# The 106 tail rows of each LSTM step copied one by one by SyncE instead of gathered by GpSimd

### Which function is being tuned?

```
h = maximum(layernorm(x), 0)                 # 6250 x 128
seq = h[dst].reshape(6250, 32, 128)          # 32 neighbours of each node
for t in 32 steps:                           # state h, c of 6250 x 128
    gates = seq[:, t] @ w_ih.T + h @ w_hh.T + b_ih + b_hh     # i, f, g, o
    c = sigmoid(f) * c + sigmoid(i) * tanh(g)
    h = sigmoid(o) * tanh(c)
out = x + h @ w_lin.T + b_lin
```

### Which lines change?

VectorE multiplies the tail's indices of all steps by 2048, which makes them byte addresses in the table, and SyncE stores them in DRAM. For each step but the first, SyncE loads that step's addresses into one partition, reads them into registers 16 at a time, and issues one DMA for each of the 106 rows into `tail_rows`. GpSimd gathers the tail of the first step only. The indices of the second step load with the inputs instead of after the table's last store, and the loads of later steps no longer wait for the use of the tail two steps back.

```diff
+LOADED = 16
+    ROW = gates * 4
+    tail_starts = nc.dram_tensor("tail_starts", (n_steps, P), I32, kind="Internal").ap()
+        tail_idx = sb("tail_idx", [n_steps, P], I32)
+        row_starts = sb("row_starts", [1, 2, P], I32)
...
+            sp.dma_start(step_idx[:, 1, :], steps[1:2, :, :].rearrange("a p n -> p (a n)")).then_inc(idx_loaded[1], 16)
+            sp.dma_start(tail_idx[:, :], tail_steps).then_inc(tail_idx_loaded, 16)
...
+            sp.wait_ge(tail_idx_scaled, 1)
+            sp.dma_start(tail_starts, tail_idx[:, :]).then_inc(tail_starts_stored, 16)
+            sp.wait_ge(tail_starts_stored, 16)
+
+            def load_starts(t, s):
+
+                sp.dma_start(row_starts[:, s, :], tail_starts[bass.ds(t, 1), :]).then_inc(row_starts_loaded[s], 16)
+
+            load_starts(1, 1)
+            for k in range(4):
+                sp.wait_ge(table_stored[k], 16 * len(range(k, n_tiles, 4)))
+            table_bytes = table.bitcast(U8).rearrange("(a n) b -> a (n b)", a=1)
+
+            def copy_tail(i, s):
+
+                t = 2 * i + s
+                if not (isinstance(i, int) and t == n_steps - 1):
+                    load_starts(t + 1, 1 - s)
+                sp.wait_ge(row_starts_loaded[s], 16 * (i + s))
+                sp.sem_inc(tails_cleared, 1)
+
+                wait_from_one(sp, tail_used, t - 1)
+                sp.sem_inc(tails_cleared, 1)
+                for r0 in range(0, tail, LOADED):
+                    r1 = min(r0 + LOADED, tail)
+                    _, starts = nc.values_load_multi_w_load_instructions(
+                        row_starts[:, s, r0:r1], engines=[mybir.EngineType.SP],
+                        min_val=0, max_val=(n_nodes - 1) * ROW,
+                        skip_runtime_bounds_check_because="the DMA itself checks the address of the row")
+                    for r, start in zip(range(r0, r1), starts):
+                        sp.dma_start(tail_rows[r:r + 1, s, :].bitcast(U8), table_bytes[:, bass.ds(start, ROW)]
+                                     ).then_inc(tail_landed[s], 16)
+
             def load_steps(i):
                 for s in range(2):
                     if isinstance(i, int) and i == 0 and s == 0:
                         continue
 
                     wait_from_one(sp, rows_used, sched.full(i, sched.width * s) - sched.full_width)
-                    wait_from_one(sp, tail_used, 2 * i + s - 1)
-                    sp.dma_start(step_idx[:, s, :], steps[bass.ds(2 * i + s, 1), :, :].rearrange("a p n -> p (a n)")
-                                 ).then_inc(idx_loaded[s], 16)
+                    if isinstance(i, int) and 2 * i + s == 2:
+                        wait_from_one(sp, tail_used, 1)
+                    if not (isinstance(i, int) and i == 0):
+                        sp.dma_start(step_idx[:, s, :], steps[bass.ds(2 * i + s, 1), :, :].rearrange("a p n -> p (a n)")
+                                     ).then_inc(idx_loaded[s], 16)
+                    copy_tail(i, s)
...
+                    if sched.is_tail(k) and not sched.first_step(i, k):
+                        continue
                     if sched.is_tail(k):
 
-                        wait_from_one(pool, tail_used, 2 * i + s - 1)
-                        pool.sem_inc(gathers_cleared, 1)
                         pool.indirect_dma_start(
                             tail_rows[:, s, :], None, table,
                             bass.IndirectOffsetOnAxis(
                                 ap=step_idx[:, s, full_tiles:full_tiles + 1].bitcast(U32), axis=0),
-                        ).then_inc(tail_landed[s], 16)
+                        ).then_inc(first_tail_landed, 16)
                         continue
...
                     if is_tail:
-                        pe.wait_ge(tail_landed[s], 16 * (i + 1))
+                        if first_step:
+                            pe.wait_ge(first_tail_landed, 16)
+                        else:
+                            pe.wait_ge(tail_landed[s], 16 * tail * (i + s))
...
+            dve.wait_ge(tail_idx_loaded, 16)
+            nc.vector.tensor_scalar(tail_idx[:, :], tail_idx[:, :], ROW, None, ALU.mult).then_inc(tail_idx_scaled, 1)
...
+        "tail_steps": np.ascontiguousarray(steps[:, :, -1]),
```

More of the change, by code:

```diff
@@ L9 @@
 U32 = mybir.dt.uint32
+U8 = mybir.dt.uint8
 ALU = mybir.AluOpType
@@ L68, in following, with lstm_gnn @@
         return None if isinstance(i, int) and i == self.passes - 1 else (i + 1, 0)
-def lstm_gnn(nc, x, steps, w_ih_t, w_hh_t, b_ih, b_hh, w_lin_t, b_lin, out):
+def lstm_gnn(nc, x, steps, tail_steps, w_ih_t, w_hh_t, b_ih, b_hh, w_lin_t, b_lin, out):
     n_nodes, dim = x.shape
@@ L192, in lstm_gnn @@
         tail_used = sem("tail_used")
+        first_tail_landed = sem("first_tail_landed")
+        tail_idx_loaded = sem("tail_idx_loaded")
+        tail_idx_scaled = sem("tail_idx_scaled")
+        tail_starts_stored = sem("tail_starts_stored")
+        row_starts_loaded = [sem(f"row_starts_loaded{s}") for s in range(2)]
+        tails_cleared = sem("tails_cleared")
         gathers_cleared = sem("gathers_cleared")
```

### Where does the old version spend its time?

How to read it: one execution, slowest core, us unless ns; L and a number is a source line. 1 busy time by engine, 2 the same in 40 slices (tenths; PEclk the granted TensorE clock), 3 DMA queues, 4 the chain that set the end, 5 groups by cost and what they waited for, 6 DMA issues and landing times.

```text
span 2012.7 us, 34361 instructions
## 1 busy us (share of the span) xinstructions
PE 1909.2 (95%) x11166; PEld 1533.4 (76%) x11166; DVE 1375.7 (68%) x2408; ACT 1443.9 (72%) x2549; POOL 1487.2 (74%) x1574
## 2 busy tenths in 40 slices
PE   7899999999999999999999999999999999999998
PEld 2367888888887777777777777777777777777787
DVE  7787767677676666666666666666666666666665
ACT  4676777777777777777777777777777777777765
POOL 6577777777777777777777777777777777777774
PEclk9999999999999999999999999999999999999999
DMA  8666777777777777777777677776777677777776
GB/s 256 208 200 199 212 211 209 210 210 210 210 210 210 209 209 211 210 210 210 209 209 210 210 210 209 209 210 210 210 210 209 210 209 210 210 210 209 210 223 179
DMA packets 148011, 422.71 MB, mean 210 GB/s; under 512 B 30793, under 2 KB 43422, under 8 KB 147978
## 3 DMA queue, kind: packets, MB, share of 16 engines
q0 software_dynamic: 123136, 401.70, 67.3%
q1 hardware_dynamic: 24692, 20.34, 3.1%
q10 hardware_dynamic: 150, 0.27, 0.0%
HBM read 406.20 MB, written 16.00 MB: 210 GB/s over the span
## 4 chain that ended last, share of the span: by engine, by line
POOL 46%; issue 20%; DVE 12%; PE 10%; ACT 7%; DMA 3%; POOLq 1%; DVEq 0%; ACTq 0%; SPq 0%
POOL rows L333 46%; DVE cell L806 3%; PE ps L463 3%; ACT cell L567 3%; DVE input_part L791 3%; DVE h_lo L825 3%; ACT ps L561 3%; DMA rows<-gate_table,step_idx 3%; PE ps L357 1%; PE ps L475 1%; PE ps L476 1%; PE ps L477 1%; POOL tail_rows L318 1%; DVE ps L799 1%; ACT tanh_c L596 1%
## 5 line engine op out<-in xcount | busy, mean ns | idle before, releaser
L333 POOL DMA_INDIRECT rows<-gate_table,step_idx x1488 | 1410.4, 948 | 458.6 <-issue 435.3
L463 PEld LDWEIGHTS ps<-ident,rows 128*128 128x128 f32 x5952 | 674.7, 141 | 244.2 <-issue 150.8
L463 PE MATMUL ps<-ident,rows 128*128 128x128 f32 x5952 | 793.0, 275 | 66.9 <-DMA rows<-gate_table,step_idx 54.4
L561 ACT ACTIVATE ps<-ps,bias_cols 128x512 f32<-128x512 f32 (+1 forms) x1235 | 766.8, 636 | 97.0 <-PE ps L477 83.6
L475 PE MATMUL ps<-h_hi,w_hh_hi 128*128 128x512 f32 x1488 | 653.5, 439 | 0.0
L476 PE MATMUL ps<-h_lo,w_hh_hi 128*128 128x512 f32 x1488 | 588.8, 396 | 0.0
L477 PE MATMUL ps<-h_hi,w_hh_lo 128*128 128x512 f32 x1488 | 586.2, 394 | 0.0
L596 ACT ACTIVATE tanh_c<-cell 128x512 f32<-128x512 f32 (+1 forms) x416 | 252.1, 606 | 407.1 <-DVE cell L806 406.6
L820 DVE TENSOR_TENSOR ps<-ps,tanh_c 128x512 f32<-128x512 f32 x372 | 260.2, 699 | 275.4 <-ACT tanh_c L596 275.4
L799 DVE TENSOR_TENSOR ps<-ps,cell 128x512 f32<-128x512 f32 (+1 forms) x403 | 268.4, 666 | 197.5 <-ACT ps L561 197.5
L477 PEld LDWEIGHTS ps<-h_hi,w_hh_lo 128*128 128x128 f32 x1488 | 279.7, 188 | 69.1
(11 more groups left out here) (56 smaller groups left out, 391.4 us busy)
## 6 DMA issues: line engine op xcount, KB each, us to landing
rows<-gate_table,step_idx POOLq DMA_INDIRECT x1488, 3.6
gate_table<-rows SPq DMA_DIRECT2D x48, 256.0 KB
out<-x_sb SPq DMA_DIRECT2D x12, 256.0 KB
x_sb<-x SPq DMA_DIRECT2D x3, 768.0 KB, 9.1
step_idx<-steps SPq DMA_DIRECT2D x32, 24.5 KB, 2.9
rows<-x,step_idx POOLq DMA_INDIRECT x48, 3.0
x_sb<-x SPq DMA_DIRECT2D x1, 512.0 KB, 5.7
tail_rows<-gate_table,step_idx POOLq DMA_INDIRECT x32, 3.6
```

The source lines that it names most:

```text
L333: pool.indirect_dma_start(rows[:, slot, j, :], None, table, bass.IndirectOffsetOnAxis(ap=step_idx[:, s, g * TPG + j:g * TPG + j + 1].bitca ...
L463: last = nc.tensor.matmul(ps[:, base + q, j * P:j * P + m], src[:, q * hid:(q + 1) * hid], ident[0:m, 0:m], start=(j == 0), stop=first_ste ...
L561: return nc.scalar.activation(bank, bank, ACT.Sigmoid, bias=bias_cols[:, q:q + 1])
```

### How fast was the old version?

| what | value |
|---|---|
| time, median of 3 | 2012.62 us (2010.75 to 2012.9) |
| the profiled execution: its time, its span | 2014.56 us, 2012.7 us |
| TensorE (PE) busy | 1909.2 us, 95% |
| GpSimd (POOL) busy, without the issuing between its instructions | 1487.2 us, 74% |
| ScalarE (ACT) busy | 1443.9 us, 72% |
| VectorE (DVE) busy | 1375.7 us, 68% |
| DMA engines, share of the span, gathers' queue / SyncE's queue | 67.3% / 3.1% |
| the chain that ended last, by engine | POOL 46%, issue 20%, DVE 12%, PE 10%, ACT 7% |

### What was predicted before the run?

The prediction took GpSimd's gathers, one every 1.25 us, to bound the kernel: 2012.6 - 38.8 for 31 gathers + 2 for small packets gives about 1976 us, range 1968 to 2000; faster by over 0.2% was given 0.83.

### Faster or slower?

Faster: a run takes 1.3% less time than it did.

The change takes the kernel from 2012.76 to 1985.43 us (medians of four runs each, on the same chip; 1985.15 to 1986.73 after): a ratio of 0.987, with a 95% interval of 0.9858 to 0.9881. The saving is 27.3 us.

A forecast was written before the change was run, and what follows sets the result against it.

The forecast's parts named there:

- GpSimd bounds the kernel, and the gathers come off one for one: GpSimd's gathers, one every 1.25 us, set the pace; taking the tail's from 31 of 32 steps saves 38.8 us.
- SyncE has the time for 106 copies in a step: SyncE's queue: 106 single-row copies at 0.25 to 0.45 us take 27 to 48 us, inside a step's 60.1 us.
- The feared case: SyncE sets the pace if address reading plus copy exceeds 0.58 us; at 0.65, about 2245 us; slower given 0.13.
- The copies hardly disturb the gathers: DMA transfers: the copies move the same bytes as the gather; smaller packets may delay others' landing a little, 2 us in all.
- 2 us for small packets: The sum's only addition: 2 us in all for the copies' smaller packets delaying the landing of other transfers.
- What the multiplication on VectorE, the store and loads of addresses and the earlier indices take from the saving is next to nothing: VectorE's multiplication, the small address store and loads, and earlier indices: named as off GpSimd, given no time in the sum.
- Nearly all of 31 x 1.25 us reaches the end: Whole kernel: GpSimd keeps the pace at 60.1 us a step, so nearly all of the 38.8 us saving reaches the end.

### Why was the prediction right, and which term was mis-sized?

The main cause, outright: GpSimd issues one gather every 1.25 us without a break and sets the pace of all steps but the first few; the change takes 31 gathers off it. With everything of the change kept and only GpSimd's tail gathers put back, into a tile that nobody reads, the kernel took 2020.19 us against 1985.43: the 31 gathers are worth 34.8 us, more than the 27.3 us that the change gained.

- **GpSimd bounds the kernel, and the gathers come off one for one: right.** From the first table gather to the last, 1907.8 us became 1871.3, 36.5 us less, where 31 x 1.25 = 38.8 had been forecast. Before the change, the idle time ahead of a gather in the middle of the run was 0.3 us whatever the profile named as its releaser; that even spacing, and not the 74% of busy time, was the mark of the bound. TensorE was busy 95% of the span in the profile and was still the engine with slack: it waited for gathered rows 40.7 us from 600 to 1600 us before, and 23.3 us after.

- **SyncE has the time for 106 copies in a step: right.** The forecast put a copy at 0.25 to 0.45 us from a bias row of the same 2 KB that had taken 0.23 us to issue. Issuing one took 0.228 us, and with its address read 0.40 us: 42.47 us for 106, in a step of 60 us. From 200 to 1900 us SyncE itself waited 344.8 us for TensorE. The feared case, over 0.58 us a copy and about 2245 us in all, was 0.18 us a copy away.

- **The copies hardly disturb the gathers: right.** The kernel before with 30 of its 32 tail gathers left out and nothing put in their place took 1977.27 us; the change with all 3286 copies, and VectorE's multiplication moved, took 1977.58 us, and a table gather took 948 ns in both. The second issues one gather less, 1.25 us, so by the medians the copies cost about 1.6 us, which is less than executions of one kernel differ by. The forecast had allowed 2 us for small packets that delay other transfers; no run shows such a delay. SyncE's queue moved 31422 packets after and 24692 before, 6730 more for 3286 copies, about two for each. The Trainium skill, *DMA: Bandwidth & Descriptors*, section "Why a DMA increments its semaphore by 16 and not by 1", has a DMA from SyncE spread over as many as 16 engines by the size of its slowest dimension that is not 1, each engine ending with its semaphore increment. By its letter a row of 2048 single bytes would be cut in 16. The trace does not agree: two packets for each copy would fit one piece of data and one increment, and the measurement decides. How the issued instruction describes the row, the trace does not show.

- **What the multiplication on VectorE, the store and loads of addresses and the earlier indices take from the saving is next to nothing: wrong for the multiplication.** This is the step that failed, and the term that was mis-sized: the forecast named these and gave them no time in its sum, where the only addition, 2 us, was put down to the copies' small packets. The multiplication takes 0.21 us, but it stands in VectorE's order ahead of the second chunk's statistics, and there it waited 8.18 us for 16 KB that SyncE issues only at 12.38 us, behind the loads of x and of the second step's indices, and that land 5.1 us later. The stages behind it, up to the table's first store, moved from 15.77 to 23.65 us, and GpSimd's first table gather from 82.1 to 89.3: 7.2 us. With only the multiplication put later in VectorE's order, after the norm of tile 20, and the same loads at the same place in the queue, the kernel took 1977.58 us, 7.85 us less. The place of the instruction in VectorE's order, and what it waits for there, had been left out.

- **Nearly all of 31 x 1.25 us reaches the end: right, but for the first steps.** Early on GpSimd has filled its eight slots and waits for TensorE to free one. Beyond the usual gap it waits 5.0 us before, 9.7 us after the change, 5.4 us with the gathers put back into the change, and 7.4 us in the change with the multiplication moved. A gather that goes while GpSimd waits only lengthens the wait, and so about 4 of the 38.8 us never came in the change; the gathers put back cost 34.8 us and not 38.8 for the same reason. With 30 tail gathers left out of the kernel before, and those of the first two steps kept, the waits stayed at 4.9 us. This is read from one trace of each kernel: no run took away TensorE's hold on GpSimd in the first steps, and why the change lost more there than the same change with the multiplication moved stays open.

The sum as the two profiled executions show it: -38.8 for the gathers, +7.2 for the late start, +4.7 for longer waits in the first steps, which leaves -26.9 of the -29.1 by which their spans differ. Of the rest, -2.4 is pace between the first and last gather and +0.2 the end. The 1488 table gathers that both kernels issue were busy 1408.1 us after and 1410.4 before, 946 ns each for 948. What sets that is not known: with the gathers put back into the change it was 946 ns too, with the multiplication moved 948 ns, and one trace of each cannot tell the kernel's part from the execution's. The forecast of 1976 us lies 1.6 us from the 1977.58 us with the multiplication moved: the mechanism held, and the late start is nearly all of what it missed. That the two come so near is in part luck: the 2 us allowed for small packets did not show, and they stand where 2.4 us of longer waits in the first steps (7.4 for 5.0) were not foreseen.

### What carries over to other kernels?

Where one engine issues at an even spacing with no wait before any item, what comes off it is worth its spacing (not its busy time), for as long as the other engines have slack, and less, down to nothing, in the stretch in which it waits for them. When a small instruction is added to an engine, look at what it waits for and what stands behind it in that engine's order: 0.21 us of work on VectorE cost 6 to 8 us here, and moving it, with nothing else changed, gave them back. When work moves to an idle engine, the number to hold against the step is the full spacing of its items (0.40 us here), not the issue alone (0.23 us).

### What did the runs show of the hardware?

A DMA from SyncE whose address comes from a register took 228 ns to issue, as long as the second bias row, 229 ns, which has a fixed address and is issued by ScalarE's queue; the register instruction that the profile shows beside it added 29 ns, and the rest of the 0.40 us lies in instructions that the profile does not count, the reading of the addresses among them; how it divides was not measured. The small transfers at the start were slow to land in the trace after: 5.1 us for the 16 KB of indices and 6.7 us for the store of the 16 KB of addresses, though they took 0.43 us each to issue. The Trainium skill, *Perfetto Trace Analysis*, section "DMA Instruction — HWDGE (DVE, Sync)", says that the profiler's time for such an instruction does not hold the movement of the data; the trace agrees, for VectorE waited 8.18 us for the landing of a load whose issue is shown as 0.43 us.
